# Five steps without an expert tile in the last block's attention, and the last block's norm and gate at other steps

**Profile.** How to read it: one execution, slowest core, us unless ns; L and a number is a source line. 1 busy time by engine, 2 the same in 40 slices (tenths; PEclk the granted TensorE clock), 3 DMA queues, 4 the chain that set the end, 5 groups by cost and what they waited for, 6 DMA issues and landing times.

```text
span 599.9 us, 7741 instructions; the slowest of 8 cores (595.2 to 599.9 us)
## 1 busy us (share of the span) xinstructions
PE 430.3 (72%) x2460; PEld 285.0 (48%) x2460; DVE 476.4 (79%) x733; ACT 341.5 (57%) x668; POOL 284.7 (47%) x285
## 2 busy tenths in 40 slices
PE   1359144358332699996767999956889899599996
PEld 1124012124112366674444676634557577367775
DVE  4846997979998899999999799998969964655332
ACT  1048567677761697974536789754647545243431
POOL 1260893956646245546233245662362851515331
PEclk9985555555555699998868999997879999799999
DMA  4410631221300042111000431220025171016430
GB/s 137 126 42 2 196 105 53 54 53 53 91 1 0 1 108 67 54 40 41 14 1 2 106 85 55 53 40 0 1 66 100 35 100 39 1 41 140 99 59 19
DMA packets 24692, 34.21 MB, mean 57 GB/s; under 512 B 5770, under 2 KB 22090, under 8 KB 24522
## 3 DMA queue, kind: packets, MB, share of 16 engines
q1 hardware_dynamic: 23596, 33.46, 23.4%
q10 hardware_dynamic: 1056, 0.26, 0.2%
HBM read 32.42 MB, written 1.28 MB: 56 GB/s over the span
## 4 chain that ended last, share of the span: by engine, by line
DVE 49%; PE 28%; issue 12%; ACT 6%; POOL 3%; DMA 1%; DVEq 0%; SPq 0%; POOLq 0%; ACTq 0%
PE bank L614 13%; PE bank L643 9%; DVE q L1018 6%; DVE pat L1181 5%; DVE rsum L1163 4%; DVE ee L1161 4%; DVE lring L1018 3%; DVE uring L1286 3%; DVE xq L1018 2%; DVE xq L1153 2%; DVE th L1018 2%; DVE qr L1018 1%; DVE rmax L1135 1%; PE bank L676 1%; PE bank L686 1%
## 5 line engine op out<-in xcount | busy, mean ns | idle before, releaser
L643 PE MATMUL bank<-w,uring 128*128 128x192 f32 x576 | 116.7, 343 | 4.3 <-POOL uring L876 4.3
L643 PEld LDWEIGHTS bank<-w,uring 128*128 128x128 f32 x576 | 103.5, 202 | 12.5 <-POOL uring L876 5.0
L876 POOL TENSOR_TENSOR uring<-uring,lring 128x384 f32<-128x384 f32 x48 | 65.1, 1360 | 79.4 <-DVE uring L1286 43.6
L614 PE MATMUL bank<-tT,w1h 128*128 128x384 f16 x384 | 99.2, 342 | 3.1 <-ACT ai L821 3.1
L614 PE MATMUL bank<-tT,w1l 128*128 128x384 f16 x384 | 98.1, 339 | 0.0
L876 POOL TENSOR_TENSOR uring<-uring,wring 128x384 f32<-128x384 f32 x48 | 53.5, 1118 | 80.7 <-DVE uring L1286 78.3
L1018 DVE TENSOR_SCALAR lring<-lring 128x384 f32<-128x384 f32 x96 | 43.8, 456 | 49.6 <-ACT lring L785 49.6
L930 POOL TENSOR_SCALAR ee<-ee,rs 128x187 f32<-128x187 f32 x96 | 55.2, 592 | 51.3 <-DVE rs L1167 51.2
L785 ACT ACTIVATE lring<-bank,lift 128x384 f32<-128x384 f32 x96 | 55.7, 580 | 31.2 <-PE bank L614 30.2
L707 ACT ACTIVATE uring<-bank 128x384 f32<-128x384 f32 x96 | 46.8, 488 | 46.5 <-PE bank L614 46.4
L1286 DVE SCALAR_TENSOR_TENSOR uring<-uring,lring 128x384 f32<-128x384 f32 x96 | 67.5, 703 | 3.3
(11 more groups left out here) (182 smaller groups left out, 822.1 us busy)
## 6 DMA issues: line engine op xcount, KB each, us to landing
lring<-w_rows SPq DMA_DIRECT2D x96, 96.0 KB, 4.2
wring<-w_rows SPq DMA_DIRECT2D x96, 96.0 KB, 4.0
lring<-in_w SPq DMA_DIRECT2D x4, 768.0 KB, 6.1
uring<-in_w SPq DMA_DIRECT2D x4, 768.0 KB, 5.8
w<-in_w SPq DMA_DIRECT2D x1, 2304.0 KB, 10.7
x<-in_x SPq DMA_DIRECT2D x8, 192.0 KB
ee<-in_wqk SPq DMA_DIRECT2D x1, 960.0 KB, 7.6
out<-res SPq DMA_DIRECT2D x8, 96.0 KB
```

The costliest lines, as they stand in the source:

```text
L614: last = mm(ps[:, 0:COLS], w[:, col:col + 128], T[:, j, :], start=n == 0, stop=n == 4)
L643: last = mm(o, slot_cols(u[t3 % RING][:, :], s), w2[:, t3, :], start=False, stop=t3 == TILES - 1, skip_group_check=True)
L876: G.tensor_tensor(u[t % RING][:], u[t % RING][:], wb[slot][:], ALU.mult).then_inc(d_act.sem, 1)
```

**Timings so far.**

- time, median of 3 runs: 600.42 us (600.22 to 601.04)
- the profiled execution's own time: 601.67 us
- its span on the slowest core: 599.9 us
- TensorE matmul busy: 430.3 us (72%)
- VectorE busy: 476.4 us (79%)
- ScalarE busy: 341.5 us (57%)
- GpSimd busy: 284.7 us (47%)
- chain that ended last: VectorE 49%, TensorE 28%, issue 12%, ScalarE 6%, GpSimd 3%

**Task.**

```python
def _layernorm(x, axis=-1, eps=1e-05): ...             # (x - mean) / sqrt(var + eps)

def tok(x, w):                                         # pairs of neighbouring tokens become one
    window = stack of x[:, 0::2], x[:, 1::2]           # (64, 187, 2, 192)
    weights = softmax(einsum('bnpc,cd->bnpd', window, w), axis=2)
    return sum(weights * window, axis=2)

def attn(x, ...):                                      # 12 heads of 16, all values on 8-bit grids
    h = fq_act(x @ fq_weight(w_qkv).T + b_qkv, s_a1)
    attn = fq_act(q @ k.T * Dh ** -0.5, s_attn)        # per head
    attn = log_int_softmax(attn, s_attn)               # integer softmax, result a power of two
    o = fq_act(attn @ v, s_a2)
    return fq_act(o @ fq_weight(w_proj).T + b_proj, s_a3)

def ffn(x, ...):                                       # 16 experts, the best 4 of each token weighted
    t = x * rsqrt(mean(x * x) + EPS) * scale
    g = t @ gate_w.T + gate_b
    vals, idx = top_k(g, 4); w = softmax(vals) / 4     # full_w: w at idx, 0 elsewhere
    h = swiglu(einsum('th,ehf->tef', t, w1) + b1)      # every expert is computed for every token
    y = einsum('tei,eih->teh', h, w2) + b2
    return x + einsum('teh,te->th', y, full_w) * 4

h = tok(x)                                             # x: (64, 375, 192) float32
h = h + attn(_layernorm(h))
h = h + ffn(_layernorm(h))                             # out: (64, 187, 192) float32
```

**Modification.**

`NO_TILE` lists five steps (78, 84, 86, 92 and 94) at which no engine has an expert tile. Every tile behind such a step is one step later: those of block 1 end at step 88 instead of 85, those of block 2 are at the steps 89 to 114 instead of 86 to 109, and those of block 3 at 115 to 138 instead of 110 to 133. `LAST_C` renames the steps of body 4 for the last block's chain: the residual and norm stay at step 106, the split goes from 107 to 109, the transposes from 108 to 111, the gate from 109 to 112, top 4 from 110 to 113, and weights from 111 to 114. The work itself is the same.

```diff
--- before.py
+++ after.py
@@ -67,6 +67,8 @@
 LAST_BODY = BLOCKS + 2
 
 FFN_EARLY = 10
+NO_TILE = (78, 84, 86, 92, 94)
+LAST_C = {10: 10, 13: 11, 15: 12, 16: 13, 17: 14, 18: 15}
 TILE_LAG, Y_LAG = 2, 4
 
 
@@ -342,7 +344,7 @@
         def score_bank(b, n):
 
             k, t = divmod(24 * b + 8 * (n // 8) - 9 + n % 8, 24)
-            return B_L if n % 2 and ffn_at(k, t)[0] < 0 else B_SC
+            return B_L if n % 2 and 24 * k + t < 48 - FFN_EARLY else B_SC
 
         def front_at(k, t):
 
@@ -360,7 +362,14 @@
 
         def ffn_at(k, t):
 
-            return divmod(24 * (k - 2) + t + FFN_EARLY, TILES)
+            n = 24 * k + t
+            if n in NO_TILE:
+                return -1, -1
+            return divmod(n - 48 + FFN_EARLY - sum(s < n for s in NO_TILE), TILES)
+
+        def c_step(k, t):
+
+            return LAST_C.get(t, -1) if k == BLOCKS else t
 
         PREP_REC, PREP_DONE = 5, 37
         POOL_VT, POOL_B1, POOL_DONE = 2, 6, 14
@@ -386,7 +395,7 @@
             if runs(k - 1):
                 Cs = {10: [("pr0", c_proj, 0), ("pr1", c_proj, 1)], 12: [("tT0", c_tT, 0), ("tT1", c_tT, 2)],
                       13: [("gate", c_gate, 0)], 15: [("wT", c_wT, 1)]}
-                jobs += [(name, k - 1, sig, i) for name, sig, i in Cs.get(t, [])]
+                jobs += [(name, k - 1, sig, i) for name, sig, i in Cs.get(c_step(k, t), [])]
             return jobs
 
 
@@ -395,7 +404,7 @@
         for k_ in range(-1, LAST_BODY + 1):
             for t_ in range(STEPS):
                 for job_, b_, _, _ in misc_jobs(k_, t_):
-                    early = ffn_at(k_, t_)[0] < 0
+                    early = 24 * k_ + t_ < 48 - FFN_EARLY
                     misc_bank[job_, b_] = len(misc_bank) % len(free_banks) if early else 0
 
         block = ctx.enter_context(nc.Block())
@@ -696,7 +705,7 @@
 
             def body(k, par):
                 for t in range(STEPS):
-                    if t == 15 and runs(k - 1):
+                    if c_step(k, t) == 15 and runs(k - 1):
                         sc.wait_ge(*c_dve.at(k - 1, C_D))
                         S.activation(gt[:], gd[:], ACT.Tanh, scale=0.5).then_inc(c_tanh.sem, 1)
                     d, f = ffn_at(k, t)
@@ -951,7 +960,7 @@
                         pool.wait_ge(w_scaled.sem, c + 1)
                         G.tensor_tensor(w1l0[:, cs], main, w1h0[:, cs], ALU.subtract)
                         G.tensor_tensor(w1l5[0:64, cs], rest, w1hR[0:64, cs], ALU.subtract).then_inc(w_ready.sem, 1)
-                    if t == 10 and runs(k - 1):
+                    if c_step(k, t) == 10 and runs(k - 1):
                         pool.wait_ge(*c_dve.at(k - 1, C_VAR))
                         G.tensor_tensor(crstd[:, 0:3], cvar[:, 0:3], negh[:, 0:3], ALU.pow).then_inc(c_rstd.sem, 1)
 
@@ -963,7 +972,7 @@
                                         ).then_inc(c_rstd.sem, 1)
                         pool.wait_ge(*c_rstd.at(k - 1, 2))
                         G.tensor_tensor(crstd2[:, 0:3], cvar2[:, 0:3], negh[:, 0:3], ALU.pow).then_inc(c_rstd.sem, 1)
-                    if t == 12 and runs(k - 1):
+                    if c_step(k, t) == 12 and runs(k - 1):
 
                         pool.wait_ge(*c_dve.at(k - 1, C_XN))
 
@@ -1316,7 +1325,7 @@
                         attention_out(k, 0)
                     if t in (2, 10) and runs(k - 1):
                         attention_out(k - 1, 1 + t // 10)
-                    if t == 14 and runs(k - 1):
+                    if c_step(k, t) == 14 and runs(k - 1):
                         c_top(k - 1)
                     for part, when, at in ((softmax_max, 0, front_at), (softmax_power, 2, back_at),
                                            (softmax_quotient, 4, front_at), (softmax_sum, 6, front_at)):
@@ -1324,11 +1333,11 @@
                             for b, g in at(k, t):
                                 part(b, g)
                     if runs(k - 1):
-                        if t == 10:
+                        if c_step(k, t) == 10:
                             c_residual(k - 1)
-                        if t == 11:
+                        if c_step(k, t) == 11:
                             c_split(k - 1, (par + 1) % 2)
-                        if t == 15:
+                        if c_step(k, t) == 15:
                             c_weights(k - 1)
 
             bodies(ve, body)
```

**Estimate beforehand.** Up to the end of the last block's attention VectorE and TensorE take turns as limit, then TensorE alone; +13.0 - 9 - 1 - 8.5 = -5.5 us, from 600.4 to 595.0 us, 8 in 10 for 589 to 601 us.

**After the run.** Slower: a run takes 1.8% more time than it did.

| | before | after |
|---|---|---|
| time, median of 4 runs | 600.58 us | 611.52 us (610.71 to 611.87) |
| ratio to before, 95% interval | | 1.018 (1.0162 to 1.0197) |
| span of the slowest core | 599.9 us | 609.4 us |
| TensorE matmul busy | 430.3 us | 421.9 us |
| VectorE busy | 476.4 us | 476.5 us |

The change made the kernel 1.8% slower, 10.9 us. No engine's busy time grew by more than 0.6 us (ScalarE, 341.5 to 342.1 us), so the time is waiting.

What follows compares the result with a forecast made beforehand.

Steps and rivals of the forecast that it cites:

- The strongest way to a slower end: Emptied steps return only 4 us, half the last block's hole stays: +5 us, about 605 us; slower by over 0.2%: 0.13.
- The tail gets 5 x 2.6 = 13.0 us longer: Behind the last block's attention, TensorE alone sets 2.6 us a tile; five moved tiles add 13.0 us.
- the closed hole: TensorE's wait before the last block's transposes: nearly all of 7.8 us goes, with some 1.2 us slow clock; 8.5 us counted.
- The emptied steps give back 9 us: In the attention, five tiles return between 5.8 us (VectorE the limit) and 13.0 us (TensorE); middle taken, 9 us.
- The hole at the third block's norm and gate: TensorE's 5.0 us hole in 430:440, eased by skipping steps 84 and 86, which delays the block's first tile; 1 us.

**Why the prediction was wrong.**

The forecast was 595.0 us, 5.5 us faster, from a sum of four terms; the kernel took 611.52 us (1.018 times before).

**The main cause, which the forecast missed altogether.** The second block's output sum on VectorE is tied to tile 4 of the next block, while TensorE's first matmul into the same banks is tied to four steps behind tile 0. Emptying the steps 92 and 94 pulls these two apart: the sum went to step 95, behind the softmax sum of step 94, and TensorE, there at step 93, stood 12.6 us. Moving that one call to step 92 brought the changed kernel to 0.998 of the time before, which is 12.0 us back; moving it to step 93 left a wait of 4.9 us and a ratio of 1.0053; and making it two steps late in the kernel before, with no tile moved, cost 6.9 us (1.0115). The failing step of the forecast was to take an emptied step as one that only loses its tile. It was never asked which other work finds its place by the tile's number. The strongest way to a slower end was named as slow round trips in the emptied steps and a hole in the tail that stays half open, 605 us; the time did end slower, but for neither reason.

The Trainium skill's page "PSUM — Partial Sum Buffer" (section "Engine vs sequencer instructions") has VectorE's queue as strictly first in, first out. The trace agrees: the sum needed only banks whose last writer, six matmuls of the group that began at 449.33 us, was long done, and it started at 465.15 us, right behind the work queued ahead of it.

**The tail gets 5 x 2.6 = 13.0 us longer, less 8.5 us for the closed hole: net +4.5 us.** Right in kind, a little short. A tile in the tail took 1.62 + 0.97 us after as before. The tail is read here from the last block's residual (`h`, the last addition before its norm) to the final sum, and the stretch ahead of it from VectorE's `pat` operation at step 82. First the kernel before, then the changed one, then the changed one with the sum at step 92, and last that one with the last block's norm chain back at its old steps:

```profile
404.00 2.50 DVE L1181 SCALAR_TENSOR_TENSOR pat<-q,ee 128x2244 bf16<-128x2244 bf16 x1
509.12 0.82 DVE L1211 SCALAR_TENSOR_TENSOR h<-pf,scal,hres 128x576 f32<-128x576 f32 x1
594.86 0.56 DVE L1294 TENSOR_TENSOR res<-res,bank 128x384 f32<-128x384 f32 x1 [3.31 <-PE bank L643]
...
402.43 2.50 DVE L1190 SCALAR_TENSOR_TENSOR pat<-q,ee 128x2244 bf16<-128x2244 bf16 x1
511.88 0.82 DVE L1220 SCALAR_TENSOR_TENSOR h<-pf,scal,hres 128x576 f32<-128x576 f32 x1
604.37 0.56 DVE L1303 TENSOR_TENSOR res<-res,bank 128x384 f32<-128x384 f32 x1 [3.31 <-PE bank L652]
...
404.43 2.50 DVE L1190 SCALAR_TENSOR_TENSOR pat<-q,ee 128x2244 bf16<-128x2244 bf16 x1
502.09 0.82 DVE L1220 SCALAR_TENSOR_TENSOR h<-pf,scal,hres 128x576 f32<-128x576 f32 x1
...
500.87 0.82 DVE L1220 SCALAR_TENSOR_TENSOR h<-pf,scal,hres 128x576 f32<-128x576 f32 x1
600.24 0.56 DVE L1303 TENSOR_TENSOR res<-res,bank 128x384 f32<-128x384 f32 x1 [3.31 <-PE bank L652]
```

The tail went from 594.86 - 509.12 = 85.7 us to 604.37 - 511.88 = 92.5 us, +6.8 us. With the chain at its old steps it took 600.24 - 500.87 = 99.4 us. So the five tiles by themselves cost 13.6 us for the 13.0 forecast, and the spread of the chain returned 6.9 us, not 8.5; in the whole time, putting the chain back cost 7.1 us (1.0099 for 0.998). The spread is what closes the hole.

**The emptied steps give back 9 us.** Near the mark once the late sum is away, and hidden by it otherwise. From that `pat` operation to the last block's residual it took 509.12 - 404.00 = 105.1 us before, 511.88 - 402.43 = 109.5 us after, and 502.09 - 404.43 = 97.7 us with the sum at step 92. So the four emptied steps of that stretch return 7.5 us on the slowest cores, and the change as made loses 4.3 us in it (109.45 - 105.12). The cores do not agree closely before (102.9 to 105.1 us; 97.6 to 98.2 us with the sum at step 92), so the 7.5 us is the upper end of what came back. What the fifth, step 78, returns is not read: it lies ahead of the stretch, whose start varies from 402.4 to 404.4 us among these kernels.

**The hole at the third block's norm and gate eases by 1 us.** Wrong in sign for TensorE's hole, and nearly nothing in time. TensorE's wait for that block's split went from 5.0 to 8.3 us and the one ahead of the transposes of its weights from 5.0 to 5.7 us, and only that for `oT` fell, from 3.3 to 2.3 us. With step 84 empty TensorE has a tile less to do before the transposes, but VectorE sets the pace there: from its `pat` operation of step 82 to those transposes it took 14.17 us in both kernels, and to those of the weights 33.7 us before and 33.3 after.

**Together.** With the late sum put right, the terms come to +6.8 - 7.5 = -0.7 us, beside -1.2 us by the ratio 0.998. So even then the 5.5 us forecast were not to be had; 2.3 us of the difference is the tail (6.8 for 4.5), the rest the attention (7.5 us for the 10 counted).

**What to carry to other kernels.**

When a schedule is made uneven, list every piece of work that finds its place by a step and every piece that finds it by a count of tiles, and check that each buffer's last reader still comes ahead of its next writer in the orders of both engines. An addition of 0.9 us that reads the banks two steps behind the turn of their next writer cost 12 us here, and in the trace it showed as one new wait of that writer. And emptying a step where two engines are near their limits returned less here than the same work costs elsewhere: four steps gave at most 7.5 us for tiles that cost 4 x 2.6 = 10.4 us in the tail.

**What the runs showed of the hardware that was not expected.**

The wait drags a slow clock behind it: after 12.6 us without a matmul the first three groups of six matmuls into the output banks took 2.28, 2.29 and 2.10 us for 1.24, 1.24 and 1.14 in the kernel before, some 3 us on top of the wait. The whole time did not pay for both in full: taking the wait away gave 12.0 us back, and in the kernel before with the sum two steps late a wait of 6.4 us cost 6.9 us of the time.
